# Perceiver layer on one core: maxima and sums over the keys turned by VectorE in 32x32 blocks instead of by TensorE

### What does this kernel compute?

```python
kv = context @ w_kv
k, v = jnp.split(kv, 2, axis=-1)
...
scores = jnp.einsum('bqhd,bkhd->bhqk', q * SCALE, k)   # 8 batches, 16 heads x 64 queries, 1601 keys
attn = jax.nn.softmax(scores, axis=-1)
out = jnp.einsum('bhqk,bkhd->bqhd', attn, v).reshape(B, SQ, INNER)
...
x = x + _L0_xattn_ref(_layernorm(x, axis=-1), ctx_1024, ...)
x = x + _L0_attn_ref(_layernorm(x, axis=-1), ...)
x = x + _L0_ffn_ref(_layernorm(x, axis=-1), ...)
```

### What was edited?

VectorE's transpose turns 32x32 blocks, so a 128x512 tile is turned within each group of 32 partitions (a quarter) only. For the maxima VectorE transposes `mx` into a bank, reduces each block of 32, copies the four quarters' results side by side onto the partitions of one quarter (`quads`), reduces over them into each of the four quarters, and transposes a broadcast of that back into the bank that `v_sub` reads. For the sums it does the same from `acc` to `rec`, with a reciprocal. TensorE's 16 transposes a unit and ScalarE's copy of `rec` are gone, with the waits for them. The sums of a unit are now turned within the next score stage, behind tile 5 (but for the first unit's and the last's).

```diff
--- before.py
+++ after.py
@@ -50,6 +50,7 @@
 QMAX = 127.0
 MIN_RANGE = 1e-6
 MASKED = -1e30
+SQUARE = 32
 
 
 def kr(k):
@@ -161,11 +162,12 @@
                 ("acc", [P, HALF], F32),
                 ("rec", [P, HALF], F32),
                 ("ostage", [P, C, HALF], F32),
-                ("col", [P, 4, 4], F32), ("gate", [P, 2], F32), ("tail_keep", [P, 2], F32),
+                ("col", [P, HALF // SQUARE], F32), ("gate", [P, 2], F32), ("tail_keep", [P, 2], F32),
                 ("stats", [P, RT, 6], F32), ("mv", [P, RT, 2], F32),
                 ("var", [P, RT], F32), ("std", [P, 2, RT], F32)):
             M[name] = mem.put(name, shape, dt)
         M["p_lo"] = mem.put("p_lo", [P, 2, KT, HALF], F32R, at=mem.offset["scores"])
+        M["quads"] = mem.put("quads", [P, P // SQUARE + 1, HALF // SQUARE], F32, at=mem.offset["scores"] + 4 * (KT - 1) * HALF)
         M["chain"], M["norms"] = Chain(sem("chain")), 0
         M["s_var"], M["s_std"], M["s_x"] = sem("variance_ready"), sem("sqrt_ready"), sem("x_loaded")
         M["s_ht"], M["s_htc"] = sem("h_transposed"), [sem("ht_even_ready"), sem("ht_odd_ready")]
@@ -444,19 +446,19 @@
     aq_hi, aq_lo, aq_raw, nat_hi, nat_lo, nat_raw = (M[n] for n in ("aq_hi", "aq_lo", "aq_raw", "nat_hi", "nat_lo", "nat_raw"))
     mx, acc, rec, col, ostage = (M[n] for n in ("mx", "acc", "rec", "col", "ostage"))
     absorbed_dram, sums_dram = dram["absorbed"], dram["sums"]
-    MAX_ROWS, MAX_COLS, SUM_ROWS, SUM_COLS, OUT = 1, 3, 2, 0, 4
+    MAX, OUT = 3, 4
+    QUADS = P // SQUARE
 
     s_rawt, s_nat = M["s_rawt"], M["s_nat"]
     s_aq = [sem(f"aq_loaded{i}") for i in range(2)]
     s_ct_hi, s_ct_lo = M["s_ct_hi"], M["s_ct_lo"]
     s_aq_hi, s_aq_lo = sem("aq_hi_ready"), sem("aq_lo_ready")
     s_sc, s_out = sem("scores_done"), sem("scores_copied")
-    s_mx, s_mt, s_mrep = sem("max_step"), sem("max_transposed"), sem("max_repeated")
-    s_mcol, s_mb = sem("max_column"), sem("max_broadcast")
+    s_mx, s_mt = sem("max_step"), sem("max_transposed")
+    s_mcol, s_mb = sem("max_column_step"), sem("max_broadcast")
     s_sub, s_exp, s_phi, s_plo = sem("shifted"), sem("exp_done"), sem("p_hi_ready"), sem("p_lo_ready")
     s_sum = sem("sum_step")
-    s_dt, s_dcol, s_drep = sem("sum_transposed"), sem("sum_column_step"), sem("sum_repeated")
-    s_db, s_rec = sem("sum_broadcast"), sem("inverse_copied")
+    s_dt, s_dcol, s_rec = sem("sum_transposed"), sem("sum_column_step"), sem("inverse_broadcast")
     s_nhi, s_nlo = sem("nat_hi_ready"), sem("nat_lo_ready")
     s_ptail, s_ntail = sem("p_tail_step"), sem("nat_tail_doubled")
     s_wp, s_wdone, s_wst = [sem("w_piece_loaded0"), sem("w_piece_loaded1")], sem("w_piece_done"), [sem("w_piece_stored0"), sem("w_piece_stored1")]
@@ -543,10 +545,6 @@
         act.wait_ge(s_sc, KT * (2 * (b - 1) + half + 1))
         act.activation(aq_hi[:, c, half * HALF:(half + 1) * HALF], aq_raw[:, i % 2, :], ACT.Copy).then_inc(s_aq_hi, 1)
 
-    def a_rec(act, u):
-        act.wait_ge(s_db, u + 1)
-        act.activation(rec[:, :], banks[SUM_COLS][:, :], ACT.Copy).then_inc(s_rec, 1)
-
 
     def v_ct(dve, u, k):
         r = ke(k)
@@ -561,24 +559,45 @@
         dve.wait_ge(s_out, KT * u + k + 1)
         if k == 1:
             if not first:
-                dve.wait_ge(s_mb, u)
+                dve.wait_ge(s_mt, u)
             before = scores[:, half, 0, :]
         else:
             dve.wait_ge(s_mx, (KT - 1) * u + k - 1)
             before = mx[0:r, :]
         dve.tensor_tensor(mx[0:r, :], scores[0:r, half, k, :], before, ALU.max).then_inc(s_mx, 1)
 
-    def v_mcol(dve, u, bank=MAX_ROWS):
+    def squares(t):
+        return t[:, :].rearrange("p (b n) -> p b n", n=SQUARE)
+
+    def quad(q):
+        return slice(SQUARE * q, SQUARE * (q + 1))
+
+    def v_mcol(dve, u, first=False, second=False):
+        blocks, side = squares(banks[MAX]), M["quads"][quad(QUADS - 1), :, :]
+        dve.wait_ge(s_mx, (KT - 1) * (u + 1))
+        if not first:
+            dve.wait_ge(s_sub, KT * u)
+        dve.transpose(banks[MAX][:, :], mx[:, :]).then_inc(s_mt, 1)
         dve.wait_ge(s_mt, u + 1)
-        dve.tensor_reduce(col[:, 0, :], banks[bank][:, :].rearrange("p (j n) -> p j n", j=4), AX.X, ALU.max).then_inc(s_mcol, 1)
-        dve.wait_ge(s_mcol, u + 1)
-        dve.tensor_copy(mx[:, :].rearrange("p (j n) -> p j n", j=4),
-                        col[:, 0, :].unsqueeze(2).to_broadcast([P, 4, P])).then_inc(s_mrep, 1)
+        if not first:
+            dve.wait_ge(s_mb, u)
+        if not (first or second):
+            dve.wait_ge(s_rec, u - 1)
+        dve.tensor_reduce(col[:, :], blocks, AX.X, ALU.max).then_inc(s_mcol, 1)
+        dve.wait_ge(s_mcol, (2 * QUADS + 1) * u + 1)
+        for q in range(QUADS):
+            dve.tensor_copy(side[:, q, :], col[quad(q), :]).then_inc(s_mcol, 1)
+        dve.wait_ge(s_mcol, (2 * QUADS + 1) * u + QUADS + 1)
+        for q in range(QUADS):
+            dve.tensor_reduce(col[quad(q), :], side[:, 0:QUADS, :].rearrange("p q b -> p b q"), AX.X,
+                              ALU.max).then_inc(s_mcol, 1)
+        dve.wait_ge(s_mcol, (2 * QUADS + 1) * (u + 1))
+        dve.transpose(blocks, col[:, :].unsqueeze(2).to_broadcast([P, HALF // SQUARE, SQUARE])).then_inc(s_mb, 1)
 
     def v_sub(dve, u, half, k):
         r = ke(k)
         dve.wait_ge(s_mb, u + 1)
-        dve.tensor_tensor(scores[0:r, half, k, :], scores[0:r, half, k, :], banks[MAX_COLS][0:r, :],
+        dve.tensor_tensor(scores[0:r, half, k, :], scores[0:r, half, k, :], banks[MAX][0:r, :],
                           ALU.subtract).then_inc(s_sub, 1)
 
     def v_plo(dve, u, half, k):
@@ -600,16 +619,24 @@
         dve.tensor_copy(nat_hi[TAIL:2 * TAIL, KT - 1, :], nat_hi[0:TAIL, KT - 1, :]).then_inc(s_ntail, 1)
 
     def v_den(dve, u, first=False):
-        dve.wait_ge(s_dt, u + 1)
-        dve.tensor_reduce(col[:, 2, :], banks[SUM_ROWS][:, :].rearrange("p (j n) -> p j n", j=4), AX.X,
-                          ALU.add).then_inc(s_dcol, 1)
-        dve.wait_ge(s_dcol, 2 * u + 1)
-        dve.reciprocal(col[:, 3, :], col[:, 2, :]).then_inc(s_dcol, 1)
-        dve.wait_ge(s_dcol, 2 * u + 2)
+        blocks, side = squares(rec), M["quads"][quad(QUADS - 1), :, :]
+        dve.wait_ge(s_sum, (KT - 1) * (u + 1))
         if not first:
             dve.wait_ge(s_o, C * u)
-        dve.tensor_copy(rec[:, :].rearrange("p (j n) -> p j n", j=4),
-                        col[:, 3, :].unsqueeze(2).to_broadcast([P, 4, P])).then_inc(s_drep, 1)
+        dve.transpose(rec[:, :], acc[:, :]).then_inc(s_dt, 1)
+        dve.wait_ge(s_dt, u + 1)
+        dve.wait_ge(s_mb, u + 1)
+        dve.tensor_reduce(col[:, :], blocks, AX.X, ALU.add).then_inc(s_dcol, 1)
+        dve.wait_ge(s_dcol, (2 * QUADS + 2) * u + 1)
+        for q in range(QUADS):
+            dve.tensor_copy(side[:, q, :], col[quad(q), :]).then_inc(s_dcol, 1)
+        dve.wait_ge(s_dcol, (2 * QUADS + 2) * u + QUADS + 1)
+        dve.tensor_reduce(side[:, QUADS, :], side[:, 0:QUADS, :].rearrange("p q b -> p b q"), AX.X, ALU.add).then_inc(s_dcol, 1)
+        dve.wait_ge(s_dcol, (2 * QUADS + 2) * u + QUADS + 2)
+        for q in range(QUADS):
+            dve.reciprocal(col[quad(q), :], side[:, QUADS, :]).then_inc(s_dcol, 1)
+        dve.wait_ge(s_dcol, (2 * QUADS + 2) * (u + 1))
+        dve.transpose(blocks, col[:, :].unsqueeze(2).to_broadcast([P, HALF // SQUARE, SQUARE])).then_inc(s_rec, 1)
 
     def v_out(dve, u, c, first=False):
         dve.wait_ge(s_pv, KT * (u + 1))
@@ -736,9 +763,6 @@
         pe.wait_ge(s_ct_lo, KT * u + k + 1)
         if k == 0 and not first:
             pe.wait_ge(s_aq_lo, QP * (b - 1) + C * (half + 1))
-            pe.wait_ge(s_rec, u - 1)
-            pe.wait_ge(s_mcol, u)
-            pe.wait_ge(s_dcol, 2 * u - 3)
         if k >= 3 or not first or half:
             wait_ring(pe, s_out, u, k)
         q = slice(half * HALF, (half + 1) * HALF)
@@ -746,33 +770,6 @@
             ins = split3(pe.matmul, banks[k % 3][0:r, :], ct_hi[:, k % 3, c, 0:r], ct_lo[:, k % 3, c, 0:r],
                          aq_hi[:, c, q], aq_lo[:, c, q], c == 0, c == C - 1)
         ins.then_inc(s_sc, 1)
-
-    def t_max_rows(pe, u, bank=MAX_ROWS):
-        pe.wait_ge(s_mx, (KT - 1) * (u + 1))
-        for j in range(4):
-            ins = pe.transpose(banks[bank][:, j * P:(j + 1) * P], mx[:, j * P:(j + 1) * P], ident[:, :])
-        ins.then_inc(s_mt, 1)
-
-    def t_max_cols(pe, u, first=False):
-        pe.wait_ge(s_mrep, u + 1)
-        if not first:
-            pe.wait_ge(s_sub, KT * u)
-        for j in range(4):
-            ins = pe.transpose(banks[MAX_COLS][:, j * P:(j + 1) * P], mx[:, j * P:(j + 1) * P], ident[:, :])
-        ins.then_inc(s_mb, 1)
-
-    def t_den_rows(pe, u, last=False):
-        pe.wait_ge(s_sum, (KT - 1) * (u + 1))
-        pe.wait_ge(s_out, KT * (u + 1 if last else u + 2))
-        for j in range(4):
```

(35 more changed lines are left out.)

### What did one profiled run look like?

How to read it: one execution, slowest core, us unless ns; L and a number is a source line. 1 busy time by engine, 2 the same in 40 slices (tenths; PEclk the granted TensorE clock), 3 DMA queues, 4 the chain that set the end, 5 groups by cost and what they waited for, 6 DMA issues and landing times. The chain is left out here.

```text
span 1460.5 us, 20492 instructions
## 1 busy us (share of the span) xinstructions
PE 1353.9 (93%) x6242; PEld 1079.0 (74%) x6242; DVE 1028.4 (70%) x1382; ACT 734.8 (50%) x1248; POOL 632.7 (43%) x495
## 2 busy tenths in 40 slices
PE   4998979999999999999999999999999999987257
PEld 3776768888888888788888888888888887864233
DVE  6746895867576857786768676767776764686877
ACT  2735554554455444544654465445544552553544
POOL 2514753564355434643564346334733551243410
PEclk9999989999999999999999999999999999998558
DMA  5592324452444242423542353335333535674000
GB/s 201 162 336 89 95 66 130 137 163 58 134 141 149 75 127 94 155 73 121 159 134 82 118 164 117 102 102 180 99 108 102 179 105 202 238 215 123 1 1 29
DMA packets 117499, 184.95 MB, mean 127 GB/s; under 512 B 11416, under 2 KB 48792, under 8 KB 117424
## 3 DMA queue, kind: packets, MB, share of 16 engines
q1 hardware_dynamic: 107072, 159.75, 33.8%
q0 software_dynamic: 7040, 19.40, 5.4%
q10 hardware_dynamic: 3312, 4.98, 0.9%
HBM read 150.02 MB, written 36.70 MB: 128 GB/s over the span
## 5 line engine op out<-in xcount | busy, mean ns | idle before, releaser
L91 PE MATMUL psum<-aq_hi,ct_hi 128*128 128x512 f32 (+1 forms) x832 | 327.7, 394 | 17.2 <-DVE ct_lo L554 16.8
L92 PE MATMUL psum<-aq_lo,ct_hi 128*128 128x512 f32 (+1 forms) x832 | 325.8, 392 | 0.0
L93 PE MATMUL psum<-aq_hi,ct_lo 128*128 128x512 f32 (+1 forms) x832 | 325.8, 392 | 0.0
L634 POOL TENSOR_TENSOR acc<-scores,acc 128x512 f32<-128x512 f32 (+1 forms) x176 | 270.0, 1534 | 90.5 <-ACT scores L522 80.8
L91 PE MATMUL psum<-p_hi,nat_hi 128*128 128x512 f32 x768 | 304.2, 396 | 3.5 <-DVE ostage L619 3.5
L93 PE MATMUL psum<-p_hi,nat_lo 128*128 128x512 f32 x768 | 300.2, 391 | 0.0
L92 PE MATMUL psum<-p_lo,nat_hi 128*128 128x512 f32 x768 | 299.6, 390 | 0.0
L569 DVE TENSOR_TENSOR mx<-scores,mx 128x512 f32<-128x512 f32 (+1 forms) x176 | 144.2, 819 | 178.1 <-ACT scores L517 177.9
L517 ACT ACTIVATE scores<-psum 128x512 f32<-128x512 f32 (+1 forms) x208 | 124.2, 597 | 269.3 <-PE psum L93 268.5
L554 DVE TENSOR_TENSOR ct_lo<-rawt,ct_hi 128x512 fp32r<-128x512 f32 (+1 forms) x205 | 204.7, 999 | 42.1 <-ACT ct_hi L509 42.0
L589 DVE TENSOR_TENSOR p_lo<-scores,p_hi 128x512 fp32r<-128x512 f32 x192 | 183.5, 961 | 49.4 <-ACT p_hi L530 26.9
(11 more groups left out here) (203 smaller groups left out, 1491.3 us busy)
## 6 DMA issues: line engine op xcount, KB each, us to landing
rawt<-in_ctx_t SPq DMA_DIRECT2D x193, 256.0 KB, 3.1
nat_raw<-in_ctx SPq DMA_DIRECT2D x96, 256.0 KB, 3.4
ctx_sums<-ostage POOLq DMA_DIRECT2D x16, 1024.0 KB, 7.6
aq_raw<-in_L_ffn_w SPq DMA_DIRECT2D x64, 256.0 KB, 3.0
sums_raw<-ctx_sums SPq DMA_DIRECT2D x32, 512.0 KB, 9.3
absorbed_q<-stage SPq DMA_DIRECT2D x32, 448.0 KB, 6.8
aq_raw<-absorbed_q SPq DMA_DIRECT2D x56, 256.0 KB, 3.5
rawt<-in_ctx_t ACTq DMA_DIRECT2D x15, 256.0 KB, 4.8
```

The costliest lines, as they stand in the source:

```text
L91: mm(out, wh, xh, start=first, stop=False)
L92: mm(out, wh, xl, start=False, stop=False)
L93: return mm(out, wl, xh, start=False, stop=last)
L634: pool.tensor_tensor(acc[0:r, :], scores[0:r, half, k, :], before, ALU.add).then_inc(s_sum, 1)
```

### How fast was the old version?

| of the profile page | value |
|---|---|
| TensorE (PE) busy | 1353.9 us, 93% |
| VectorE (DVE) busy | 1028.4 us, 70% |
| ScalarE (ACT) busy | 734.8 us, 50% |
| GpSimd (POOL) busy | 632.7 us, 43% |
| L91, first matmul of a score product, idle before it | 17.2 us, of it 16.8 until DVE ct_lo L554 |
| L573, L604, reductions of 128x512 | 692 and 683 ns each |
| L607, reciprocal of 128x4 | 178 ns each |

### What was expected?

The prediction took TensorE to bound the kernel where the change acts, busy 70.00 of a turn's 70 us, so its saved time counts if VectorE keeps up. 1460.3 - 28 + 7 + 3 = 1442 us, range 1432 to 1454.

### What happened to the run time?

New time over old: 0.9962, so close to no change.

The changed kernel takes 1453.71 us (median of 8 runs) beside 1460.82 us of the kernel before; the ratio is 0.9962, with a 95% interval of 0.9949 to 0.9974. Two of the eight executions of the kernel before, at 2782 and 3739 us, are in its median and not in the ratio. By the ratio the change saves 5.5 us, by the medians 7.1, where 18 were forecast; 1453.71 lies within the range of 1432 to 1454, at its very edge. The profiled executions differ by more, 1451.7 us of span against 1460.5.

What follows compares the result with a forecast made beforehand.

Steps and rivals of the forecast that it cites:

- TensorE's transposes: Product stages on TensorE: removing 16 transposes a unit saves 1.76 us a unit, 28 us over 16 units.
- The maxima cost nothing at the head of the product stage: Turning the maxima on VectorE, 3.5 to 4 us, is no loss, since the old head took 6 us.
- The waits in the score stages: Sums ahead of ct_lo 9: some 1 us lost in each of 7 even units, 7 us; nothing in odd ones.
- The way to the other side: VectorE's transposes and small copies take twice the time, GpSimd contending; 14 score stages lose 35 us: about 1467; slower 0.06.
- The start: First two units, where most waits for ct_lo lie: VectorE's longer chain costs an estimated 3 us more.

### Why was the prediction wrong?

The prediction said 1442 us: 28 us saved on TensorE, 7 lost by waits in the score stages, 3 lost at the start. It had the direction and the mechanism, and it mis-sized one term, the 7 us of waits, which measured 22.1.

**The main cause.** The block of the sums (4.3 us on VectorE) stands in the score stage behind tile 5, ahead of ct_lo of tile 9, the low part of a context tile, without which TensorE cannot make that tile's scores. The low parts are made only three tiles (8.2 us) ahead. In six of the score stages (units 3, 7, 8, 10, 12 and 14) VectorE comes late with it, and they are 22.1 us longer together. With this block moved behind tile 9, and nothing else changed, the kernel took 1434.4 us instead of 1453.7, so its place alone cost 19.3 us. With only the sums on VectorE, behind tile 5, it took 1466.3 us, slower than before; with only the maxima there 1451.3.

**TensorE's transposes: 28 us forecast.** Right, and a little low. The forecast read 1.76 us a unit from the starts of the matmuls around the transposes; the product stages became 1.88 us shorter (36.4 to 34.51), 30 us over 16 units. TensorE had no idle time there, and all of it counted.

**The maxima cost nothing at the head of the product stage.** Right for the later units: from the last running maximum to the first shift it took 4.3 us behind the score stage of unit 8, against 6.0 in the stage that the forecast read. With only the maxima on VectorE one score stage of units 3 to 15 was longer than before, that of unit 7 by 1.9 us.

**The waits in the score stages: 7 us forecast. This is the step that failed.** The forecast put ct_lo of tile 9 about 1 us late in seven even units and expected nothing in the odd ones. It was 22.1 us: 16.0 us of waits, and 6.1 behind them, where the stages went on more slowly. The trace after shows three parts of it:

1. The wait was 2.2 to 2.4 us in each of the even units 8 to 14, not 1. The forecast gave ct_lo of tile 9 its undisturbed 0.7 us, though it had just read 1.78 for tile 8. In unit 8 it took 1.76 while GpSimd's subtraction for `aq_lo` ran:

```profile
661.38 1.80 POOL L672 TENSOR_TENSOR aq_lo<-aq_raw,aq_hi 128x512 fp32r<-128x512 f32 x1 [4.75 <-ACT aq_hi L546]
```

It starts at 661.38 and ends at 663.18, and ct_lo of tile 9 runs from 661.97 to 663.73. That is 1.1 of the missing 1.4 us; the block took 4.3 instead of 4.0, which is the other 0.3. In unit 12 it was the same; in units 10 and 14 ct_lo of tile 9 took 0.68, and the running maximum just ahead of it 1.68 and 1.59 instead of 0.65. That GpSimd's instruction is what held them was not tried by itself, but the whole trace bears it out: of 113 ct_lo of 128x512 that began while GpSimd was idle none took more than 0.70 us, and of 76 that began while it was busy 69 took over 1 us, up to 1.79. The Trainium skill, page "SBUF — State Buffer", section "Who interferes with whom", has a rule that fits: a VectorE instruction with two SBUF inputs contends with a GpSimd instruction that reads SBUF. By this rule ct_lo and GpSimd's subtraction would hold each other up, and the trace agrees (1.76 us in unit 8 beside the subtraction, 0.68 for the next ct_lo without one).

2. The matmuls behind some waits were slow. TensorE waited 2.36 us in the score stage of unit 12, and the stage lasted 4.27 longer. The windows of the changed kernel (PE busy, PEclk, DMA share, GB/s), first behind the wait in unit 8, then behind the one in unit 12:

```profile
666.00:669.00 3.00, 3.00 (x15) 1.00 0.00 0
...
950.00:953.00 3.00, 3.00 (x10) 0.63 0.18 66
953.00:956.00 3.00, 3.00 (x15) 1.00 0.00 0
```

Before both waits the granted clock was 1.00, the level of 2.4 GHz. In unit 12 the matmuls after the wait start 0.43 us apart, near twice the usual 0.23, and the clock of the stretch is 0.63, so most of it ran at the level of 1.2 GHz; in unit 8 it stayed at 1.00. The clock was low behind the waits in units 3 and 7 too (0.50 from 304 to 306 us, 0.55 from 592 to 594). The forecast held only the wait itself.

```profile
945.90 0.39 PE L94 MATMUL psum<-aq_hi,ct_lo 128*128 128x512 f32 x1
948.65 0.70 PE L92 MATMUL psum<-aq_hi,ct_hi 128*128 128x512 f32 x1 [2.36 <-DVE ct_lo L552]
949.15 0.63 PE L93 MATMUL psum<-aq_lo,ct_hi 128*128 128x512 f32 x1
949.57 0.63 PE L94 MATMUL psum<-aq_hi,ct_lo 128*128 128x512 f32 x1
```

The Trainium skill's page "TensorE: Matmul & The Clock Gate", Part 1, says that a gate sets the array's clock by how busy TensorE has been of late; the trace agrees in so far as the window at 0.63 lies just behind a wait, though the matmuls behind the wait in unit 8 stayed at 1.00.

3. Two odd units, 3 and 7, lost 4.3 and 5.7 us, where the forecast held nothing. In unit 3 ct_lo took 1.77 to 1.78 us for tiles 4 to 7 (0.69 in the kernel before) and one running maximum 3.02, beside GpSimd's `nat_lo`, so VectorE was late before the sums began, 21.4 us into the stage. Why GpSimd met VectorE there only in this unit stays open. Unit 7 had waits before the change as well, and 1.8 to 1.9 of its 5.7 us stayed with the sums behind tile 9 and with the sums back on TensorE. Against that, the even units 4 and 6 did not wait: there ct_lo of tile 8 took 0.68 us, not 1.78, and the block began 18.8 us into the stage, not 20.4 as in unit 8. With ct_lo of tile 9 ready at 24.3 us they were only some 0.2 us ahead of TensorE, which needs it at 24.5 (nine tiles of 2.72 us); in unit 8 it was ready at 27.0. In the other five odd units it was as close, at 24.0 to 24.3.

The way to the other side that the forecast named, a stall of 2.5 us in all 14 score stages, had the size of one wait and not its cause or its spread: in unit 8 the transposes took 0.70 and 0.71 us and the four small copies 0.77 together, undisturbed, and eight of the stages did not wait.

**The start: 3 us forecast.** About right in size: from the first score matmul to the product stage of unit 1 it took 169.8 us, 1.0 more than before, though TensorE has 24 transposes fewer in it, 2.8 us at the price above. That makes 3.8 us lost. The first product stage has a new wait of 4.0 us for p_lo, the low part of the probabilities, behind this chain of the maxima:

```profile
157.60 0.71 DVE L580 STREAM_TRANSPOSE psum<-mx 128x512 f32<-128x512 f32 x1
158.35 0.69 DVE L586 TENSOR_REDUCE col<-psum 128x16 f32<-128x512 f32 x1
159.07 3.72 DVE L589 COPY quads<-col 32x16 f32<-32x16 f32 x4
162.83 1.10 DVE L592 TENSOR_REDUCE col<-quads 32x16 f32<-32x64 f32 x4
163.97 0.73 DVE L595 STREAM_TRANSPOSE psum<-col 128x512 f32<-128x512 f32 x1
164.72 4.06 DVE L608 TENSOR_TENSOR p_lo<-scores,p_hi 128x512 fp32r<-128x512 f32 x3
```

Turning the maxima later there only moved the wait on: with the sums behind tile 9 the time was 1434.4 us without and 1433.7 with that edit.

Put together with the measured sizes: 1460.3 - 30.1 + 22.1 + 3.8 = 1456.1 us, against 1453.7 measured. The 2.4 us between them are less than the last part varies by itself: from the product stage of unit 14 to the end it took 278.3 us here and 281.4 with the sums behind tile 9, though the code of that stretch is the same.

### What carries over to other kernels?

Work taken off the bounding engine was worth its whole time here (1.88 us a unit), but the engine that takes it over must be read tile by tile, not by its busy share: VectorE had 20 of 70 us free in a turn, and yet in six of fourteen score stages it did not have 4.3 us to spare ahead of ct_lo of tile 9, and in the other eight only just. Put such a block behind the last thing that the bounding engine waits for in the stage (here 19 us for one number). Where a term of the sum is a small difference between two large times, use the disturbed durations that the rows show, and add what the clock does after a wait.

### What did the runs show of the hardware that was not expected?

- **Small copies between quarters took six to seven times as long beside GpSimd.** Undisturbed the four copies of 32x16 took 0.77 us together (0.17 each). In the first product stage they took 3.72: three took 1.04, 1.22 and 1.19 us while GpSimd ran three subtractions one behind the other, and the fourth, which began when these had ended, 0.17. In the whole trace 8 of the 128 small copies began while GpSimd was busy and took 0.71 to 1.28 us; none of the other 120 took more than 0.18.

```profile
158.79 3.77 POOL L666 TENSOR_TENSOR nat_lo<-nat_raw,nat_hi 128x512 fp32r<-128x512 f32 x3
```

The reduction of 128x512 and the transposes at either side kept their 0.69 to 0.73 us, though GpSimd was busy then too. The Trainium skill's page "SBUF — State Buffer", section "SBUF: two separate sides", calls the port pair of VectorE and GpSimd an exclusive lock, held for a whole instruction; three copies of 1.04 to 1.22 us beside three subtractions that started 1.25 us apart agree with that.

- **A transpose of 128x512 in 32x32 blocks costs about as much as a reduction**: 0.73 us from SBUF to PSUM, 0.70 from SBUF to SBUF, and from a repeated column 0.73 to PSUM and 0.71 to SBUF, in f32; the reduction took 0.69.

- **Equal waits do not have equal costs.** Waits of 2.36 and 2.40 us with a full clock before them made the stages of units 12 and 8 4.27 and 2.70 us longer. What sets whether the clock falls stays open here.
